# Two transformer layers on one core: a reordered projection stage, with GpSimd taking four subtractions of the bf16 split

**Profile.** How to read it: one execution, slowest core, us unless ns; L and a number is a source line. 1 busy time by engine, 2 the same in 40 slices (tenths; PEclk the granted TensorE clock), 3 DMA queues, 4 the chain that set the end, 5 groups by cost and what they waited for, 6 DMA issues and landing times.

```text
span 602.6 us, 8767 instructions
## 1 busy us (share of the span) xinstructions
PE 521.8 (87%) x2717; PEld 252.4 (42%) x2717; DVE 357.1 (59%) x1044; ACT 255.5 (42%) x402; POOL 202.1 (34%) x403
## 2 busy tenths in 40 slices
PE   7866988989999886999687689999899999879993
PEld 4432332333432353677443333323333324437782
DVE  3879579878740266222787776778778303742227
ACT  3431544655476541442023335346465764313320
POOL 6322433322132025674241134233131220175740
PEclk7995679999999999999787758689999999889997
DMA  8267440004035550231404660000030356112316
GB/s 284 70 194 229 144 141 2 2 2 125 11 119 141 149 175 22 88 100 66 146 17 157 213 216 29 2 3 0 11 118 19 110 145 194 57 43 71 104 58 208
DMA packets 44837, 60.06 MB, mean 100 GB/s; under 512 B 6717, under 2 KB 38301, under 8 KB 44792
## 3 DMA queue, kind: packets, MB, share of 16 engines
q1 hardware_dynamic: 40936, 50.63, 27.3%
q0 software_dynamic: 3584, 8.36, 4.4%
q10 hardware_dynamic: 272, 0.52, 0.2%
HBM read 43.57 MB, written 15.73 MB: 98 GB/s over the span
## 4 chain that ended last, share of the span: by engine, by line
PE 60%; DVE 15%; issue 14%; ACT 5%; POOL 3%; DMA 2%; DVEq 0%; POOLq 0%; ACTq 0%; SPq 0%
PE banks L1293 11%; PE banks L1231 9%; PE banks L1278 8%; PE banks L1526 6%; PE banks L1544 5%; PE banks L1221 4%; PE banks L1332 4%; ACT probs L741 3%; DVE rowmax_a L964 3%; PE banks L1312 3%; DVE dump L960 2%; DVE x_sb L906 2%; DVE work_all L930 2%; PE banks L1207 2%; PE banks L1300 1%
## 5 line engine op out<-in xcount | busy, mean ns | idle before, releaser
L741 ACT ACTIVATE probs<-banks 128x1024 f32<-128x1024 f32 (+2 forms) x160 | 143.8, 938 | 93.4 <-PE banks L1278 91.6
L1231 PE MATMUL banks<-arena 96*128 96x512 bf16 (+3 forms) x384 | 121.7, 378 | 27.4 <-DVE rowmax L960 15.7
L960 DVE CUSTOM_DVE_ANT_0 dump<-banks,mask 128x128 bf16<-128x128 f32 (+3 forms) x256 | 117.6, 486 | 31.5 <-PE banks L1231 29.1
L964 DVE TENSOR_REDUCE rowmax_a<-banks 128x1 f32<-128x512 f32 x128 | 88.0, 687 | 18.4 <-PE banks L1231 16.7
L1278 PE MATMUL banks<-arena 99*128 99x512 bf16 (+3 forms) x384 | 93.9, 347 | 5.0 <-ACT probs L741 4.1
L595 POOL TENSOR_SCALAR_AFFINE_SELECT probs<-probs 128x256 f32<-128x256 f32 x128 | 50.4, 405 | 139.1 <-ACT probs L741 139.1
L1293 PE MATMUL banks<-probs,arena 128*17 128x512 f32 (+3 forms) x768 | 84.1, 515 | 0.0
L1231 PEld LDWEIGHTS banks<-arena 96*128 96x128 bf16 x384 | 39.2, 103 | 99.3 <-DVE rowmax L960 44.2
L1278 PEld LDWEIGHTS banks<-arena 99*128 99x128 bf16 x384 | 31.7, 102 | 54.0 <-ACT probs L741 21.4
L1168 DVE TENSOR_TENSOR probs<-work_all,banks 128x176 f32<-128x176 f32 x32 | 10.8, 338 | 58.7 <-ACT work_all L856 58.7
L1526 PE MATMUL banks<-arena,work_all 128*128 128x352 f32 x128 | 43.3, 461 | 0.5 <-ACT work_all L849 0.5
(11 more groups left out here) (133 smaller groups left out, 650.4 us busy)
## 6 DMA issues: line engine op xcount, KB each, us to landing
arena<-wgu_dram SPq DMA_DIRECT2D x32, 352.0 KB
part_dram<-parts_all SPq DMA_DIRECT2D x24, 256.0 KB, 3.0
arena<-part_dram SPq DMA_DIRECT2D x32, 192.0 KB, 3.0
arena<-wdown_dram SPq DMA_DIRECT2D x32, 176.0 KB
arena<-part_dram SPq DMA_DIRECT2D x32, 128.0 KB, 2.8
probs<-y_dram SPq DMA_DIRECT2D x16, 256.0 KB, 4.4
arena<-part_dram SPq DMA_DIRECT2D x32, 64.0 KB, 2.6
y_dram<-work_all SPq DMA_DIRECT2D x8, 256.0 KB, 3.1
```

Source lines behind the costliest of these rows:

```text
L741: nc.scalar.activation(probs(n, j, heads)[:, :, 0:width], head_scores(a, s, j, heads), ACT.Exp, scale=HD ** -0.5).then_inc(s2_read, 1)
L960: nc.vector.tensor_tensor_reduce(out=dump[:, n % 2, 0:width], in0=scores, in1=mask[:, S - width:S], scale=1.0, scalar=NEG, op0=ALU.add, op ...
L964: nc.vector.tensor_reduce(out=rowmax_a[place], in_=scores, axis=AX.X, op=ALU.max).then_inc(s1_read, 1)
L1231: nc.tensor.matmul(bank(turn_bank(w))[:, 0:width], qk_st[0:SR, g, 0, c, j, t % CT * P:(t % CT + 1) * P], qk_st[0:SR, g, 1, first // HALF, ...
```

**Timings so far.**

| quantity | value |
|---|---|
| median of three runs | 599.81 us |
| the profiled execution's own time | 604.4 us |
| its span in the profile | 602.6 us |
| TensorE busy | 521.8 us (87%) |
| VectorE busy | 357.1 us (59%) |
| ScalarE busy | 255.5 us (42%) |
| GpSimd busy | 202.1 us (34%) |
| share of the chain that ended last: TensorE, VectorE, issue | 60%, 15%, 14% |
| mean granted clock of TensorE | 0.906 |

**Task.**

```python
x = x + attention_a(layernorm(x), Wq, Wk, Wv, Wo)   # layer 0
x = x + moe(layernorm(x), gate_w, w_gate, w_up, w_down, ws_gate, ws_up, ws_down)
x = x + attention_b(layernorm(x), Wq, Wk, Wv, Wo)   # layer 1
x = x + moe(layernorm(x), gate_w, w_gate, w_up, w_down, ws_gate, ws_up, ws_down)

# attention
q, k, v = x @ Wq.T, x @ Wk.T, x @ Wv.T              # 16 heads of 16
q, k = rope(q), rope(k)
attn = softmax(where(causal, q @ k.T / sqrt(16), -inf))
out = (attn @ v) @ Wo.T
```

**Change tried.** In the projection stage the eight V products come after the last q and k product, where four of them stood between the two chunks; all sides use two PSUM banks (5 and 4). VectorE normalizes tiles 4 and 5 ahead of the first rotation, takes the rotation in halves with moments and normalizations between them, and runs chunk 0's two `rest` and two `low` back to back. SyncE issues the stores of k and q part by part, then the loads. ScalarE copies all transposes before it copies V. Ahead of three of the first four transposed tiles TensorE runs six 128-column matmuls on ones. For chunk 1, the two `rest` and the two `low` are GpSimd's, around `split_max` of the first group; a new wait on `low_ready` keeps the rotation of pairs 2 and 3 behind the reading of the same buffer.

```diff
--- before.py
+++ after.py
@@ -82,10 +82,11 @@
 FEATS = 3
 PAIRS = 4
 SIDES = 2 * NT
-SIDE_XT = [0, 1, 2, 3, 8, 9, 10, 11]
-SIDE_V = [4, 5, 6, 7, 12, 13, 14, 15]
+SIDE_XT = [0, 1, 2, 3, 4, 5, 6, 7]
+SIDE_V = [8, 9, 10, 11, 12, 13, 14, 15]
 DOWN_BANKS = [5, 4, 2, 3, 0, 1, 6, 7]
 CLOCK_START = 45
+CLOCK_SIDE = 6
 
 
 
@@ -296,7 +297,7 @@
             return probs_b[:, place:place + heads, :]
 
         def side_bank(r):
-            return 5 - r % 2 if r < SIDE_V[CT] else 7 - 3 * (r % 2)
+            return 5 - r % 2
 
         def pair_bank(p, f):
             return (6 if p % 2 else 2) + f
@@ -456,25 +457,16 @@
             def stack_chunk(l, c):
 
                 k, q = 2 * c, 2 * c + 1
-                sp.wait_ge(hi_ready, l * PAIRS + k + 1)
-                store_part(k, "hi")
-                sp.wait_ge(mid_ready, l * PAIRS + k + 1)
-                store_part(k, "mid")
-                sp.wait_ge(low_ready, l * PAIRS + k + 1)
-                store_part(k, "lo")
-                sp.wait_ge(hi_ready, l * PAIRS + q + 1)
-                store_part(q, "hi")
+                for part, ready in (("hi", hi_ready), ("mid", mid_ready), ("lo", low_ready)):
+                    sp.wait_ge(ready, l * PAIRS + k + 1)
+                    store_part(k, part)
+                    sp.wait_ge(ready, l * PAIRS + q + 1)
+                    store_part(q, part)
                 sp.wait_ge(part_stored[k], 16 * PARTS * (l + 1))
                 load_stack(k, 0)
-                sp.wait_ge(mid_ready, l * PAIRS + q + 1)
-                store_part(q, "mid")
-                sp.wait_ge(low_ready, l * PAIRS + q + 1)
-                store_part(q, "lo")
-                load_stack(k, 1)
                 sp.wait_ge(part_stored[q], 16 * PARTS * (l + 1))
                 load_stack(q, 0)
-                load_stack(q, 1)
-                for g in range(2, NG):
+                for g in range(1, NG):
                     load_stack(k, g)
                     load_stack(q, g)
 
@@ -585,6 +577,17 @@
                 pool.wait_ge(rope_mul, l * 2 * PAIRS + 2 * p + 2)
                 nc.gpsimd.tensor_tensor(w[:, 0], w[:, 0], w[:, 2], ALU.subtract).then_inc(rope_sub, 1)
 
+            def rest(l, p):
+
+                b, w = 1 - p % 2, work[:, p % 2, 0:2]
+                pool.wait_ge(hi_ready, l * PAIRS + p + 1)
+                nc.gpsimd.tensor_tensor(w, w, parts[:, b, 0], ALU.subtract).then_inc(rest_ready, 1)
+
+            def low(l, p):
+                i, b = l * PAIRS + p, 1 - p % 2
+                pool.wait_ge(mid_ready, i + 1)
+                nc.gpsimd.tensor_tensor(parts[:, b, 2], work[:, p % 2, 0:2], parts[:, b, 1], ALU.subtract).then_inc(low_ready, 1)
+
             def causal(l, a, s):
 
                 n = step_number(l, a, s)
@@ -637,8 +640,8 @@
                     deviation(2 * l, t)
                 deviation(2 * l, 4)
                 deviation(2 * l, 5)
+                deviation(2 * l, 6)
                 rope_first(l, 0)
-                deviation(2 * l, 6)
                 deviation(2 * l, 7)
                 for p in range(1, PAIRS):
                     rope_first(l, p)
@@ -650,8 +653,12 @@
                     nc.gpsimd.tensor_copy(place[:, :], place_i[:, :, :].rearrange("p k t -> p (k t)")).then_inc(tables_ready, 1)
 
                 nc.gpsimd.memset(v_x[:, :, :, HD:VW], 1.0).then_inc(v_fixed, 1)
+                rest(l, 2)
+                rest(l, 3)
                 split_max(l, 0)
                 store_max(l, 0)
+                low(l, 2)
+                low(l, 3)
                 for a, s in STEPS:
                     if s == MAX_DONE[a // NG] and a + 1 < NA:
                         split_max(l, a + 1)
@@ -782,15 +789,13 @@
                 for t in range(CT):
                     copy_side_xT(l, t)
                 high(l, 0)
+                for t in range(CT, NT):
+                    copy_side_xT(l, t)
+                high(l, 1)
+                middle(l, 0)
+                middle(l, 1)
                 for t in range(CT):
                     copy_v(l, t)
-                copy_side_xT(l, 4)
-                copy_side_xT(l, 5)
-                middle(l, 0)
-                copy_side_xT(l, 6)
-                copy_side_xT(l, 7)
-                high(l, 1)
-                middle(l, 1)
                 high(l, 2)
                 for t in range(CT, NT):
                     copy_v(l, t)
@@ -917,17 +922,22 @@
                 nc.vector.tensor_tensor(x_sb[:, t, :], x_sb[:, t, :], bank(DOWN_BANKS[t])[:, 0:H], ALU.add).then_inc(shared_added, 1)
                 dve.wait_ge(shared_added, i + 1)
 
-            def rope_products(l, p):
+            def rope_half(l, p, f):
 
                 c, w = p // 2, work[:, p % 2]
                 table = (rope_sb[:, :, :] if l == 0 else rope_sb[:, ::-1, :])[:, :, c * HALF:(c + 1) * HALF]
-                if l == 0:
+                if l == 0 and f == 0:
                     dve.wait_ge(rope_loaded[c], 16)
-                for f in range(2):
-                    dve.wait_ge(qk_done, (l * PAIRS + p) * 2 + f + 1)
-                    both = bank(pair_bank(p, f)).rearrange("p (o n) -> p o n", o=1).to_broadcast([P, 2, HALF])
-                    to = w[:, 1:3] if f else w[:, 0:4:3]
-                    nc.vector.tensor_tensor(to, both, table, ALU.mult).then_inc(rope_mul, 1)
+                if p >= 2 and f == 0:
+                    dve.wait_ge(low_ready, l * PAIRS + p - 1)
+                dve.wait_ge(qk_done, (l * PAIRS + p) * 2 + f + 1)
+                both = bank(pair_bank(p, f)).rearrange("p (o n) -> p o n", o=1).to_broadcast([P, 2, HALF])
+                to = w[:, 1:3] if f else w[:, 0:4:3]
+                nc.vector.tensor_tensor(to, both, table, ALU.mult).then_inc(rope_mul, 1)
+
+            def rope_second(l, p):
+
+                w = work[:, p % 2]
                 dve.wait_ge(rope_mul, (l * PAIRS + p) * 2 + 2)
                 nc.vector.tensor_tensor(w[:, 1], w[:, 1], w[:, 3], ALU.add).then_inc(rope_add, 1)
 
@@ -1088,35 +1098,29 @@
 
                 more_moments(4)
                 more_moments(5)
-                rope_products(l, 0)
-                more_moments(6)
-                more_moments(7)
                 normalize(2 * l, 4)
                 normalize(2 * l, 5)
-                rope_products(l, 1)
-                rest(l, 0)
+                rope_half(l, 0, 0)
+                more_moments(6)
+                rope_half(l, 0, 1)
+                rope_second(l, 0)
+                more_moments(7)
+                rope_half(l, 1, 0)
                 normalize(2 * l, 6)
                 normalize(2 * l, 7)
+                rope_half(l, 1, 1)
+                rope_second(l, 1)
+                rest(l, 0)
+                rest(l, 1)
                 low(l, 0)
-                rest(l, 1)
                 low(l, 1)
-                rope_products(l, 2)
-                rope_products(l, 3)
+                for p in (2, 3):
+                    rope_half(l, p, 0)
+                    rope_half(l, p, 1)
+                    rope_second(l, p)
                 if l == 0:
                     dve.wait_ge(mask_ready, 1)
-                for w in range(0, 4):
-                    pass1_unit(l, w)
-                rest(l, 2)
-                for w in range(4, 8):
-                    pass1_unit(l, w)
-                low(l, 2)
-                for w in range(8, 12):
-                    pass1_unit(l, w)
-                rest(l, 3)
-                for w in range(12, UNITS):
-                    pass1_unit(l, w)
-                low(l, 3)
-                for w in range(UNITS, EARLY):
+                for w in range(EARLY):
                     pass1_unit(l, w)
                 for a, s in STEPS:
                     for w in step_units(a, s):
@@ -1181,19 +1185,25 @@
 
         @block.tensor
         def _(pe):
+            def keep_clock(n, b):
+
+
+                for _ in range(n):
+                    nc.tensor.matmul(bank(b)[:, 0:P], ones_b[:, :], ones_b[:, :], start=True, stop=True)
+
             def side_wait(l, r):
 
-                if r == SIDE_V[CT]:
-                    pe.wait_ge(rope_mul, (l + 1) * 2 * PAIRS)
-                elif r >= 2:
+                if r >= 2:
                     pe.wait_ge(side_copied, l * SIDES + r - 1)
                 elif l > 0:
                     pe.wait_ge(shared_added, (l - 1) * NT + 2)
 
             def side_xT(l, t):
                 r = SIDE_XT[t]
+                side_wait(l, r)
+                if 0 < t < CT:
+                    keep_clock(CLOCK_SIDE, side_bank(r))
                 pe.wait_ge(xn_ready, 2 * l * NT + t + 1)
-                side_wait(l, r)
                 for k in range(KT):
                     last = nc.tensor.transpose(bank(side_bank(r))[:, k * P:(k + 1) * P], xn[:, t % CT, k * P:(k + 1) * P],
                                                ident[:, :])
@@ -1368,12 +1378,6 @@
                 if part == 3:
                     last.then_inc(shared_up, 1)
 
-            def keep_clock(n, b):
-
-
```

(9 more changed lines are left out.)

**Outcome.** The kernel now needs 2.9% less time.

The changed kernel takes 582.23 us, median of four runs (580.51 to 587.5), against 600.81 us for the kernel before (598.69 to 603.4): a ratio of 0.9714, 95% interval 0.9649 to 0.9779. The profiled execution took 580.51 us, its span is 578.8 us, and the mean granted clock of TensorE is 0.934, where it was 0.906. Timed again later on another chip, the same kernel took 584.26 us against 603.95 us, ratio 0.9748 (0.9667 to 0.983). One caution for the comparison of the two profiles: the profiled execution of the kernel before, 604.4 us, was longer than all four timed ones, while that of the changed kernel was the quickest of its four. The two spans differ by 23.8 us, the two medians by 18.6 us.

A forecast was written before the change was run, and what follows sets the result against it. A serial chain at each layer's start, then VectorE in the first score pass, was taken as the bound. 2.5 + 3.7 us in layer 1, 3 + 3.7 + 1 in layer 0, less 2: 12 us off 599.8, 588.0 us, range 582 to 597.

The forecast's parts named there:

- 2.5 us of reordering: Layer 1 start: with normalizations ahead of the rotation, the first score pass starts about 2 to 3 us earlier; 2.5 us summed.
- 3.7 us of subtractions: First score pass, each layer: VectorE gives up four 1.22 us subtractions, three of them, 3.7 us, ahead of the first group's maximum.
- 3 us of reordering: Layer 0 start: the reordered projection stage was entered in the sum with 3 us.
- 1 us of clock: Layer 0 projection: added matmuls before the first tiles' transposes lift the clock, 1 us; nothing in layer 1.
- The 2 us taken off for GpSimd: Deduction from the summed saving: 2 us for GpSimd holding masks and chunk 1's stacks.
- a rotation 5.3 us earlier: Layer 1, chunk 1: the rotation of its q and k products comes 5.3 us earlier, with normalizations ahead.
- 3.6 us for the V products: Layer 1 projection: V products moved behind the last q and k product take back about 3.6 us of the earlier rotation.
- about 3.5 us each, 14 us a layer: GpSimd's price for chunk 1's four subtractions, from 1.77 us for half the width; two finish before the first maximum.
- chunk 1's q and k products 5.2 us earlier: Layer 1 projection: chunk 1's q and k products begin near 315.2 instead of 320.4.
- The strongest way to the other side: GpSimd's 14 us a layer makes masks and chunk 1's stacks late; TensorE waits 9 us per layer, kernel 604 us.

**Why the prediction was right, and where its sizes were off.**

The forecast was 588.0 us, 12 us off; measured are 582.2 us, 18.6 us off. The direction and both mechanisms held, but every term of the sum was too small, and what it took off was not there. The measured median lies only 0.2 us inside the range of 582 to 597 us, less than it is known to; that it is inside is partly luck.

**The main cause** is two savings of like size on the serial chain at the start of each layer. VectorE is rid of chunk 1's four subtractions ahead of pass 2: the stretch from the first unit of pass 1 to the first transpose of a maximum on TensorE went from 13.3 and 13.7 us to 9.2 us in both layers, 8.6 us. And the projections of the two chunks are ordered otherwise, with VectorE's new order needed for it and, in layer 0, a clock kept up by added matmuls: the stretch from the start to pass 1 went from 40.6 to 33.9 us in layer 0, and that from the fourth normalization to pass 1 from 36.6 to 32.7 us in layer 1, 10.6 us. These four stretches together give 19.2 us, next to 18.6 us between the medians and 23.8 us between the two profiled spans. The GpSimd part alone took the kernel from 599.5 to 588.73 us; the reordering and the added matmuls alone gave 595.12 us on the same chip.

**The sum, term by term.** For layer 1 the forecast had 2.5 us of reordering and 3.7 us of subtractions; measured are 3.9 and 4.5 us. For layer 0 it had 3 us of reordering, 1 us of clock and 3.7 us of subtractions; measured are 3.3, 3.4 and 4.2 us. The 2 us taken off for GpSimd did not come. The largest misses are thus the clock in layer 0 (2.4 us) and that deduction (2 us). The 2.5 us did not follow from its own working either: a rotation 5.3 us earlier, less 3.6 us for the V products and some waiting, is at most 1.7 us, and not 2 to 3 us.

**What the subtractions cost VectorE.** The prediction counted three of 1.22 us ahead of the first maximum, 3.7 us a layer. The stretch shrank by 4.2 us in layer 0 and 4.5 us in layer 1. The missing part is a wait between the two engines: before, GpSimd's first instruction of the maximum's split ran beside VectorE's fourth subtraction and took 1.18 us; with that subtraction gone it took 0.28 us. In the trace of before, layer 1, it starts 0.18 us behind the subtraction:

```profile
345.91 1.22 DVE L942 TENSOR_TENSOR parts_all<-work_all,parts_all 128x1024 bf16<-128x1024 f32 x1
...
346.09 1.18 POOL L607 TENSOR_SCALAR shift<-rowmax 128x16 bf16<-128x16 f32 x1 [12.45 <-DVE rowmax L960]
```

The Trainium skill, "SBUF — State Buffer", section "Who interferes with whom", states that a VectorE instruction with two SBUF inputs contends with a GpSimd instruction that reads SBUF, and that such contention is an exclusive lock; the trace agrees, with 1.18 against 0.28 us.

**What they cost GpSimd.** The prediction doubled 1.77 us for half the width to about 3.5 us each, 14 us a layer, and took off 2 us for masks and stacks that come late. Each takes 2.1 us, 8.5 us a layer. Chunk 1's parts are indeed complete 6.4 to 6.6 us behind the first transpose of a maximum, where before they were complete 1.7 us ahead of it, but TensorE waits neither for its stacks nor for a mask in the first 57 us behind that transpose: the 2 us are not there. The 1.77 us was no clean price. In each of its eight instances GpSimd's rotary subtraction starts with VectorE's rotary addition of 0.69 us on the same buffer; beside the one at 331.60 us stands

```profile
331.56 0.69 DVE L932 TENSOR_TENSOR work_all<-work_all 128x512 f32<-128x512 f32 x1
```

Less the 0.65 us by which they overlap, it is 1.12 us for half the width, 2.24 us for the whole, next to the 2.13 us measured. That the overlap is a wait is inferred from these numbers; no run had the one without the other. The Trainium skill, "GPSIMD Engine Reference", section "Elementwise — side-by-side cycle accounting", gives about 2.6 cycles an element for a float32 `tensor_tensor`; at its 1.2 GHz an estimate by it is 2.2 us for 1024 elements, and the trace agrees with 2.13 us, with one of the two inputs in bf16 here.

**The reordering in layer 1.** The prediction had chunk 1's q and k products 5.2 us earlier and pass 1 some 2.5 us earlier. From the fourth normalization, q and k came 4.9 us earlier (21.8 to 16.9 us) and pass 1 3.9 us earlier. The V products behind them took back 2.1 us, not 3.6 us: 7.0 us went by from the end of the q and k products to pass 1, with all eight V products in them, where before it was 4.9 us (1.4 us of waiting for VectorE and then four products); the q and k products were also 1.05 us shorter. The position of the V products proved to be neutral: with four of them put back between the chunks the kernel took 584.23 us beside 584.26 us. What the gain needs is VectorE's order. With the old one put back in the changed kernel, tiles 6 and 7 were normalized 20.0 us after the fourth tile instead of 15.1 us, both projection stages were as long as before the change, and the kernel took 595.28 us.

**The reordering and the clock in layer 0.** The prediction had 3 + 1 us, measured are 6.7 us. The mis-sized term is the clock. Six small matmuls ahead of each of three transposed tiles kept the granted clock at 1.00 from 9 to 17 us, where without them it was 0.50 and 0.68: the first transpose of a maximum came 3.4 us earlier with them, which leaves 3.3 us for the reordering. In layer 1 they did nothing, as predicted. There two of the three intervals between the tiles are 2.4 us long, six matmuls fill 0.85 us of one, and the granted clock was 0.50 in the 5 us around the fourth tile (285 to 290 us), and 0.50 in the same stretch without them. That the 3.4 us reach the end isn't shown: without the added matmuls the kernel took 582.9 us, a ratio of 0.9687 with an interval that holds 0.9714.

**What lies outside these stretches.** In its profiled execution the kernel before lost 4.0 us more to a half clock in the attention stage of layer 1, a term that the prediction did not have. The clock fell from 1.00 to 0.50 at about 381 us and stayed for 16 us, in which TensorE was busy for 15.96 us; in the 4 us ahead, at a granted clock of 0.94, TensorE had been busy for 2.84 us. The changed kernel with VectorE doing chunk 1's four subtractions again has the same half clock in the same place, again 16 us long and with 15.96 us busy, 2.84 us in the 4 us ahead; none of the six traces in which GpSimd does the four subtractions has it. So in these eight traces it goes with VectorE's doing them. By what path is not shown, and chance is not ruled out, since both profiled executions were long for their kernels (604.4 us beside a median of 600.81 us, 598.8 us beside 595.12 us). Nor is it shown how much of it the medians hold. An estimate: 16 us at 0.50 take 0.013 off the mean clock of a span of 602.6 us, from 0.919 to 0.906; most executions of the kernel before of 599.5 us or less had 0.925 or more, so they probably did not hold it. The four stretches, 19.2 us, are enough for the 18.6 us between the medians without it. What the reordering without the GpSimd part gave back stays open: its four stretches are 10.9 us shorter than before, its median only 4.4 us less. Its profile, with the longest rest of all, 503.6 us, is of an execution 3.7 us above its median, which explains a part only.

The strongest way to the other side, GpSimd making the masks and stacks late by 9 us a layer, did not come about: GpSimd was through with each subtraction in 2.1 us, and chunk 1's parts were complete at 49.7 us in layer 0, where VectorE had them at 52.2 us before.

**What to carry to other kernels.**

On a serial chain of several engines, look at what an in-order engine has queued ahead of the item that others wait for: here the normalizations of two tiles stood behind a rotation and a subtraction that the second chunk's products did not need, and putting VectorE's old order back cost 13 us, where putting four V products back cost nothing. Which of the moves in that order does it was not tried one by one. Work that an engine does between the items of a stretch that it bounds costs that stretch its full length, and an idle engine at almost twice the price per item still pays. Before a duration is scaled up from a row, check what the neighbouring engine did during it; a row can hold a wait for the other engine.

**What the runs showed of the hardware.**

- GpSimd and VectorE stretch each other's instructions on SBUF. A GpSimd `tensor_scalar` of 16 columns took 1.18 us beside a VectorE subtraction of 1.22 us and 0.28 us without. The other way round, a VectorE subtraction of 1.22 us took 2.28 us in layer 1 of the kernel before, where it started 1.2 us ahead of the end of GpSimd's rotary subtraction:

```profile
315.66 1.77 POOL L586 TENSOR_TENSOR work_all<-work_all 128x512 f32<-128x512 f32 x1 [1.92 <-DVE work_all L930]
316.23 2.28 DVE L937 TENSOR_TENSOR work_all<-work_all,parts_all 128x1024 f32<-128x1024 f32 x1
```

- Eighteen matmuls of 128 columns on ones, 0.50 us for each six at full clock, kept the granted clock at 1.00 from 9 to 17 us in layer 0, where it was 0.50 and 0.68 without them, and the first transpose of a maximum came 3.4 us earlier.
- One program's time differs with the granted clock from one execution to the next: the kernel before took 596.38 us in one execution at a mean of 0.928, and 603.75 us in another at 0.906.
